# Edge stage of a graph layer: gathers written out into five buffers, the squared length inside VectorE's sum, a zero score column in place of two small operations

### Which function is being tuned?

```python
r = edge_vector / (norm(edge_vector) + 1e-12); sh1 = sqrt(3) * r
x0, x1 = split(atom_feature)                        # 64 scalars, 64 vectors of 3
s0, s1 = lin(x0[src], x1[src], ls0, ls1)
h0, h1 = fctp(s0, s1, sh1, t1_00, t1_11, t1_01, t1_10)
h0, h1 = lin(h0, h1, lh0, lh1)
sc = leaky_relu(h0) @ lsc * INV_MUL                 # 64 scores of an edge
full = concatenate([sc, zeros(edges, 192)])         # and 192 scores that are zero
act = softmax(full)
o0, o1 = fctp(h0, h1, sh1, t2_00, t2_11, t2_01, t2_10)
msgs = act * concatenate([o0, o1.reshape(-1, 192)])
agg = segment_sum(msgs, dst)
return atom_feature + agg
```

### Which lines change?

GpSimd's 100 turns are written out without a loop; each gather reads its row numbers straight from `src_i`, so ScalarE's copies to `stage` and the small addition on `scr` go. `G` has `GB` = 5 buffers, and the loops of the other engines hold 10 turns instead of 4. GpSimd's multiplication by `s2` goes; VectorE's one addition that makes `o0` becomes four operations, one for each tile, that multiply and add. The score weights change sign and get a 65th column of zeros; VectorE's minimum over 65 columns is then the bias of the exponentials (`scale=-1.0`), without the negation that followed the maximum, and the 65th exponential is `en`, which ScalarE made in an operation of its own. The weighted exponentials go to a buffer of their own, `ew`.

```diff
-UN = 4
+UN = 10
+GB = 5
+SC0 = 65
...
-                e.tensor_scalar_mul(k["LSC2"][0:64, :], k["LSC2"][0:64, :], C)
-                e.tensor_scalar_mul(k["LSC2"][64:128, :], k["LSC2"][64:128, :], -C).then_inc(ev3, 1)
+                e.memset(k["LSC2"][:, 64:SC0], 0.0)
+                e.tensor_scalar_mul(k["LSC2"][0:64, 0:64], k["LSC2"][0:64, 0:64], -C)
+                e.tensor_scalar_mul(k["LSC2"][64:128, 0:64], k["LSC2"][64:128, 0:64], C).then_inc(ev3, 1)
...
-        G = m.sb("G", [P, UN, GT, T0W])
+        G = m.sb("G", [P, GB, GT, T0W])
...
-        ex = m.sb("ex", [P, GT, 64])
+        ex = m.sb("ex", [P, GT, SC0])
+        ew = m.sb("ew", [P, GT, 64])
+        en = ex[:, :, 64]
...
-                    q = G[:, b, :, 448:512]
-                    e.tensor_tensor(q, q, cols(k["s2"], g * GT, GT).unsqueeze(2).to_broadcast([P, GT, 64]), ALU.mult).then_inc(q_ok, 1)
-
-
-                gathers(e, scr, scr_ok, staged, landed, d["tab0"], lambda b, j: G[:, b, j, :], stage,
-                        lambda g: [(uv_ok, g - UN + 1), (o0_ok, g - UN + 1), (xt_ps, g - UN + 1)],
-                        after=lambda g, b: None if isinstance(g, int) and g == 0 else direct(g - 1, (b - 1) % UN))
-                direct(NG - 1, (NG - 1) % UN)
+                for g in range(NG):
+                    b = g % GB
+                    wait(e, uv_ok, g - GB + 1)
+                    wait(e, o0_ok, g - GB + 1)
+                    wait(e, xt_ps, g - GB + 1)
+                    for j in range(GT):
+                        e.indirect_dma_start(out=G[:, b, j, :], out_offset=None, in_=d["tab0"],
+                                             in_offset=bass.IndirectOffsetOnAxis(ap=cols(k["src_i"], g * GT + j, 1), axis=0)
+                                             ).then_inc(landed[b], 16)
+                    if g > 0:
+                        direct(g - 1)
+                direct(NG - 1)
...
-                    sc = ps_s[:, 0:GT * 64].rearrange("p (t c) -> p t c", t=GT)
-                    e.tensor_reduce(mx[:, :], sc, AX.X, ALU.max).then_inc(mx_ok, 1)
-                    e.wait_ge(mx_ok, g + 1)
-                    wait(e, en_ok, g)
                     wait(e, ex_ok, g)
-                    e.tensor_scalar(nm[:, :], mx[:, :], -1.0, 0.0, ALU.mult, ALU.min).then_inc(nm_ok, 1)
+                    sc = ps_s[:, 0:GT * SC0].rearrange("p (t c) -> p t c", t=GT)
+                    e.tensor_reduce(nm[:, :], sc, AX.X, ALU.min).then_inc(nm_ok, 1)
...
-                    e.tensor_tensor(o0[:, :, :], four(ps_p)[:, :, 0:64], G[:, b, :, 448:512], ALU.add).then_inc(o0_ok, 1)
+                    for t in range(GT):
+                        x = e.scalar_tensor_tensor(o0[:, t, :], G[:, b % GB, t, 448:512], cols(k["s2"], g * GT + t, 1), four(ps_p)[:, t, 0:64],
+                                                   ALU.mult, ALU.add)
+                    x.then_inc(o0_ok, 1)
...
-                        x = e.activation(ex[:, t, :], ps_s[:, t * 64:(t + 1) * 64], ACT.Exp, bias=nm[:, t:t + 1],
+                        x = e.activation(ex[:, t, :], ps_s[:, t * SC0:(t + 1) * SC0], ACT.Exp, bias=nm[:, t:t + 1], scale=-1.0,
                                          accum_out=zs[:, t:t + 1])
                     x.then_inc(ex_ok, 1)
-                    e.activation(en[:, :], nm[:, :], ACT.Exp).then_inc(en_ok, 1)
...
-                        if not last:
-                            stage_sources(e, k, stage, g + UN, b, it + 1, landed, staged)
```

More of the change, by code:

```diff
@@ L333, in _ @@
                     e.dma_start(w[:, i, :], d[n]).then_inc(w_in, 16)
-                e.dma_start(k["LSC2"][0:64, :], d["lsc"]).then_inc(w_in, 16)
-                e.dma_start(k["LSC2"][64:128, :], d["lsc"]).then_inc(w_in, 16)
+                e.dma_start(k["LSC2"][0:64, 0:64], d["lsc"]).then_inc(w_in, 16)
+                e.dma_start(k["LSC2"][64:128, 0:64], d["lsc"]).then_inc(w_in, 16)
                 e.wait_ge(w_in, 14 * 16)
@@ L622, in one_hots @@
                            cols(k["dstep"], blk * GT, GT).unsqueeze(2).to_broadcast([P, GT, P]), ALU.is_equal)
[L625 to L653, removed]
 def edges0(nc, d, k):
@@ L659, in edges0 @@
         m = Mem(nc, ctx, "edges0")
-        G = m.sb("G", [P, UN, GT, T0W])
-        stage = m.sb("stage", [P, UN, GT], I32)
-        scr = m.sb("scr", [P, 2])
+        G = m.sb("G", [P, GB, GT, T0W])
         ring = m.sb("ring", [P, RING, A])
@@ L667, in edges0 @@
         HT = m.sb("HT", [P, 2, GT * P])
-        mx = m.sb("mx", [P, GT])
         nm = m.sb("nm", [P, GT])
-        ex = m.sb("ex", [P, GT, 64])
-        en, zs, z, rz, enr = (m.sb(n, [P, GT]) for n in ("en", "zs", "z", "rz", "enr"))
+        ex = m.sb("ex", [P, GT, SC0])
+        ew = m.sb("ew", [P, GT, 64])
+        en = ex[:, :, 64]
+        zs, z, rz, enr = (m.sb(n, [P, GT]) for n in ("zs", "z", "rz", "enr"))
         rr = m.sb("rr", [P, GT, 3])
@@ L682, in edges0 @@
         S = m.sem
[L683 to L689, removed]
+        landed = [S(f"landed{i}") for i in range(GB)]
+        xm_ok, xs_ok, xr_ok, xt_ps, xt_sb, h_ps, h_sb, p_ps, sc_ps = (S(n) for n in (
+            "xm_ok", "xs_ok", "xr_ok", "xt_ps", "xt_sb", "h_ps", "h_sb", "p_ps", "sc_ps"))
+        nm_ok, ex_ok, z_ok, rz_ok, enr_ok, rr_ok, o0_ok, uv_ok, ud_ok, m0_ok, m1_ok = (S(n) for n in (
+            "nm_ok", "ex_ok", "z_ok", "rz_ok", "enr_ok", "rr_ok", "o0_ok", "uv_ok", "ud_ok", "m0_ok", "m1_ok"))
+        hot_ok, sum_ps, acc_ok, w_ok = (S(n) for n in ("hot_ok", "sum_ps", "acc_ok", "w_ok"))
         acc = k["acc0"]
@@ L695, in _, with direct @@
             def _(e):
-                def direct(g, b):
+                def direct(g):
                     e.wait_ge(xm_ok, g + 1)
                     wait(e, xr_ok, g)
-                    e.tensor_tensor(xs[:, :, :], xm[:, b % 2, :, 0, :], xm[:, b % 2, :, 1, :], ALU.add).then_inc(xs_ok, 1)
+                    e.tensor_tensor(xs[:, :, :], xm[:, g % 2, :, 0, :], xm[:, g % 2, :, 1, :], ALU.add).then_inc(xs_ok, 1)
                     e.wait_ge(xs_ok, g + 1)
-                    e.tensor_tensor(G[:, b, :, 64:128], xs[:, :, :], xm[:, b % 2, :, 2, :], ALU.add).then_inc(xr_ok, 1)
-                    q = G[:, b, :, 448:512]
-                    e.tensor_tensor(q, q, cols(k["s2"], g * GT, GT).unsqueeze(2).to_broadcast([P, GT, 64]), ALU.mult).then_inc(q_ok, 1)
-                gathers(e, scr, scr_ok, staged, landed, d["tab0"], lambda b, j: G[:, b, j, :], stage,
-                        lambda g: [(uv_ok, g - UN + 1), (o0_ok, g - UN + 1), (xt_ps, g - UN + 1)],
-                        after=lambda g, b: None if isinstance(g, int) and g == 0 else direct(g - 1, (b - 1) % UN))
-                direct(NG - 1, (NG - 1) % UN)
+                    e.tensor_tensor(G[:, g % GB, :, 64:128], xs[:, :, :], xm[:, g % 2, :, 2, :], ALU.add).then_inc(xr_ok, 1)
+                for g in range(NG):
[10 more added lines that the diff above has]
+                direct(NG - 1)
             @block.vector
@@ L718, in turn @@
                 def turn(g, b, it):
-                    e.wait_ge(landed[b], (it + 1) * 16 * GT)
-                    x1 = G[:, b, :, 64:256].rearrange("p t (m u) -> p t m u", m=3)
+                    e.wait_ge(landed[b % GB], (it * (UN // GB) + b // GB + 1) * 16 * GT)
+                    x1 = G[:, b % GB, :, 64:256].rearrange("p t (m u) -> p t m u", m=3)
                     r = tiles(k["r"], g * GT, GT).unsqueeze(3).to_broadcast([P, GT, 3, 64])
@@ L728, in largest @@
                     e.wait_ge(sc_ps, g + 1)
-                    wait(e, nm_ok, g)
-                    sc = ps_s[:, 0:GT * 64].rearrange("p (t c) -> p t c", t=GT)
-                    e.tensor_reduce(mx[:, :], sc, AX.X, ALU.max).then_inc(mx_ok, 1)
-                    e.wait_ge(mx_ok, g + 1)
-                    wait(e, en_ok, g)
                     wait(e, ex_ok, g)
-                    e.tensor_scalar(nm[:, :], mx[:, :], -1.0, 0.0, ALU.mult, ALU.min).then_inc(nm_ok, 1)
+                    sc = ps_s[:, 0:GT * SC0].rearrange("p (t c) -> p t c", t=GT)
+                    e.tensor_reduce(nm[:, :], sc, AX.X, ALU.min).then_inc(nm_ok, 1)
                 def weights(g, between):
-                    e.wait_ge(en_ok, g + 1)
                     e.wait_ge(ex_ok, g + 1)
                     wait(e, rz_ok, g)
-                    e.scalar_tensor_tensor(z[:, :], en[:, :], 192.0, zs[:, :], ALU.mult, ALU.add).then_inc(z_ok, 1)
+                    e.scalar_tensor_tensor(z[:, :], en, 191.0, zs[:, :], ALU.mult, ALU.add).then_inc(z_ok, 1)
                     e.wait_ge(z_ok, g + 1)
@@ L748, in weights @@
                     wait(e, m1_ok, g)
-                    e.tensor_tensor(enr[:, :], en[:, :], rz[:, :], ALU.mult).then_inc(enr_ok, 1)
+                    e.tensor_tensor(enr[:, :], en, rz[:, :], ALU.mult).then_inc(enr_ok, 1)
                     between()
@@ L760, in scalar_sum @@
                     e.wait_ge(p_ps, g + 1)
-                    e.wait_ge(q_ok, g + 1)
                     wait(e, m0_ok, g)
```

(24 more changed lines are left out.)

### What does the profiler show before the change?

The page is one execution under the profiler, slowest core; times in us unless marked ns, Lnnn a source line. Parts: engine busy times, 40 slices in busy tenths (PEclk is TensorE's granted clock), DMA queues, the critical chain, the costliest instruction groups (busy, mean ns, idle before and its releaser), DMA issues. The chain is left out here.

```text
span 2402.3 us, 36385 instructions
## 1 busy us (share of the span) xinstructions
PE 1694.8 (71%) x7792; PEld 1249.5 (52%) x7793; DVE 1633.7 (68%) x3786; ACT 1111.0 (46%) x4075; POOL 1240.2 (52%) x1422
## 2 busy tenths in 40 slices
PE   2186776777777777707876777777777776428997
PEld 1174665665666666504454444444444443327997
DVE  4436888888887878838357888888888887642222
ACT  0035777777777767503233333333333331423443
POOL 0008888888787787300036555555555551262444
PEclk9556889888888878958899899998999998558999
DMA  2654444444444444252346445555555543436884
GB/s 79 163 176 140 131 133 134 126 132 130 126 135 127 126 128 128 51 167 69 131 133 178 140 141 142 143 142 143 143 143 143 146 140 91 145 104 177 206 210 133
DMA packets 154233, 328.92 MB, mean 137 GB/s; under 512 B 20811, under 2 KB 78444, under 8 KB 153990
## 3 DMA queue, kind: packets, MB, share of 16 engines
q0 software_dynamic: 76384, 228.92, 35.0%
q1 hardware_dynamic: 49862, 70.98, 9.3%
q10 hardware_dynamic: 27872, 27.71, 4.2%
HBM read 267.62 MB, written 61.00 MB: 137 GB/s over the span
## 5 line engine op out<-in xcount | busy, mean ns | idle before, releaser
L1321 POOL DMA_INDIRECT att_G<-vq,k_src_s x424 | 427.2, 1008 | 425.1 <-PE att_ps_a L1482 212.1
L643 POOL DMA_INDIRECT edges_G<-tab,edges_stage x400 | 419.1, 1048 | 119.8 <-issue 109.3
L1482 PE MATMUL att_ps_a<-att_G,k_X 128*128 128x264 f32 x848 | 315.2, 502 | 133.3 <-DVE att_G L1396 73.2
L1482 PEld LDWEIGHTS att_ps_a<-att_G,k_X 128*128 128x128 f32 x848 | 158.4, 225 | 281.5 <-DVE l_acc L1406 159.4
L1406 DVE TENSOR_TENSOR l_acc<-l_acc,att_ps_a 128x264 f32 x424 | 181.1, 427 | 99.9 <-PE att_ps_a L1482 74.5
L1514 ACT ACTIVATE att_hotT<-att_ps_t 128x512 f32<-128x512 f32 x106 | 62.6, 591 | 403.0 <-PE att_ps_t L1439 403.0
L839 PEld LDWEIGHTS edges_ps_a<-edges_ring,edges_hot 128*128 128x128 f32 x848 | 179.1, 214 | 102.8 <-issue 81.9
L839 PE MATMUL edges_ps_a<-edges_ring,edges_hot 128*128 x848 | 225.9, 412 | 4.7 <-DVE l_acc L791 4.7
L847 PE MATMUL edges_ps_x<-k_ident,edges_G 128*128 128x128 f32 x400 | 80.1, 334 | 200.7 <-POOL edges_G L702 200.7
L1447 PE MATMUL att_ps_k<-l_K,att_hotT 128*128 x848 | 210.8, 392 | 6.3 <-DVE att_G L1338 5.9
L791 DVE TENSOR_TENSOR l_acc<-l_acc,edges_ps_a 128x256 f32 x424 | 175.2, 413 | 33.4 <-DVE l_acc L791 18.9
(11 more groups left out here) (367 smaller groups left out, 3654.1 us busy)
## 6 DMA issues: line engine op xcount, KB each, us to landing
l_acc<-in_W SPq DMA_DIRECT2D x56, 512.0 KB
xg<-blanks_zeros ACTq DMA_DIRECT2D x8, 3354.0 KB, 28.3
l_acc<-xg SPq DMA_DIRECT2D x56, 129.0 KB, 3.9
att_G<-vq,k_src_s POOLq DMA_INDIRECT x424, 3.7
tab<-nodes_row SPq DMA_DIRECT2D x25, 256.0 KB, 2.0
edges_G<-tab,edges_stage POOLq DMA_INDIRECT x400, 3.6
vq<-qkv_row SPq DMA_DIRECT2D x25, 256.0 KB, 2.0
l_W<-in_W SPq DMA_DIRECT2D x1, 4096.0 KB, 16.8
```

Source lines behind the costliest of these rows:

```text
L643: e.indirect_dma_start(out=buffer(b, j), out_offset=None, in_=table, in_offset=bass.IndirectOffsetOnAxis(ap=stage[:, b, j:j + 1], axis=0)) ...
L1321: e.indirect_dma_start(out=G[:, (g % NB) * GT + j, :], out_offset=None, in_=d["vq"], in_offset=bass.IndirectOffsetOnAxis(ap=k["src_s"][:, ...
L1482: e.matmul(ps_a[s % 2][:, 0:A], hot[:, g % 12, j, :], G[:, (g % NB) * GT + j, 0:A], start=True, stop=True).then_inc(sum_ps, 1)
```

### What were the times without the change?

| | |
|---|---|
| median of 3 runs | 2395.8 us (2395.34 to 2396.25) |
| the profiled execution | 2404.03 us, span 2402.3 us |
| TensorE busy | 1694.8 us, 71% |
| VectorE busy | 1633.7 us, 68% |
| GpSimd busy | 1240.2 us, 52% |
| ScalarE busy | 1111.0 us, 46% |
| gathers of the edge stage (line 643) | 400, 419.1 us busy, 119.8 us idle before them |

### Faster or slower?

Change in run time: -0.32%.

The changed kernel takes 2394.35 us (median of 20 runs, 2388.59 to 2396.18) against 2401.42 us (20 runs, 2389.20 to 2411.04) of the kernel before, measured beside it: ratio 0.9968, 95% interval 0.9953 to 0.9982. That is 7 us faster, where 93 us were forecast. All that the change takes away from GpSimd is gone, and the stage is hardly shorter: from VectorE's first operation of turn 10 to that of turn 95 a turn takes 8.05 us on average, and took 8.08 before.

A forecast was written before the change was run, and what follows sets the result against it. GpSimd was taken to bound the first layer's edge stage at 8.04 us a turn; the change removes 1.08, VectorE takes back a little, leaving 0.93 over 100 turns, 93 us: 2303 us, range 2282 to 2342.

The forecast's parts named there:

- VectorE ends near where it was, 6.3 to 6.6 us, with short semaphore waits on top: Edge stage, first layer: VectorE, 6.6 us busy a turn, stays close behind GpSimd and takes back a little gain.
- The four operations: VectorE's sum making `o0`: at most 0.22 us and at least 0.16 each, 0.64 to 0.88 in all, replacing 0.42.
- the removed negation: VectorE's small negation in the edge stage: its loss was counted as 0.52 us saved a turn.
- Gathers, their gaps and the two additions stay, about 7.0 us a turn: GpSimd's edge-stage turn, 8.04 us before, after losing 1.08 us for the multiplication, carrying addition and wait.
- The named way to a miss: GpSimd's gathers, written out, held up 1 us a turn by longer program: about 2400 us, not faster; slower 0.04, same 0.04.
- The fifth buffer "matters little": Gather buffers of the edge stage: a fifth matters little where GpSimd is itself the pace; no size given.

### Why the forecast of 2303 us missed: VectorE took over as the pace

The forecast was that GpSimd sets the pace of the edge stage, that the change takes 1.08 us a turn from it, and that 0.93 us of that, 93 us over 100 turns, would show, as VectorE takes back a little; 2394.35 us were measured, 7 us less than before.

**Right: what bounded the kernel before, and what GpSimd can do when nothing holds it up.** GpSimd's own work and issue gaps filled all of its time before. Relieved, it can do a turn in 7.1 us, close to the forecast 7.0. This is shown by a kernel that has the change but no loops in the edge stage and one addition instead of four multiply-and-add operations on VectorE (the multiplication by the squared length is left out of it): it took 2303.33 us, its turn was 7.11 us, and GpSimd was again without a wait for VectorE. That this is also the forecast time is partly luck, as the forecast kernel has that multiplication.

**Wrong: "VectorE ends near where it was, 6.3 to 6.6 us, with short semaphore waits on top".** This is the step that failed. VectorE became the engine that all others wait for. An ordinary turn of the changed kernel alternates between about 7.35 and 8.05 us, 7.70 on average, and every tenth takes about 12 us. VectorE's busy time rose from 329 to 354 us of 400, and of the rest only 0.6 us is a wait for another engine. Three terms were missing or mis-sized:

- *The four operations.* The estimate was 0.64 to 0.88 us for the four in place of 0.42. The timeline shows them in 0.84 to 0.96 us, 0.85 on average; one takes 0.27 us and they overlap a little. The size was inside the estimate, but it was booked against slack that wasn't there. With the one addition alone put back (the multiplication left out) the kernel took 2353.51 us, 41 us less.
- *The blocking moved.* The forecast took the whole 0.52 us of the removed negation as a saving. In the trace before, that operation took 0.17 us in the 18 turns where it did not overlap an addition of GpSimd, and 0.57 us in the 82 where it did. The blocking did not go with it: it fell on the two small operations of the softmax's sum, 0.16 us before, now 0.75 and 0.55 us. That is 0.59 + 0.39 us more, while the negation (0.35 us of blocking) and the weighting (0.65 to 0.42 us) were freed of 0.58: a net loss of about 0.4 us a turn. With GpSimd's additions cut to 4 columns both operations took 0.16 us and the kernel 2300.03 us, 94 us less; that takes away all that they blocked of VectorE, not only what the change added, and work of GpSimd too.
- *The loops.* The forecast did not look at `UN` going from 4 to 10 at all. Each jump back of VectorE's loop of ten turns stops it for 3.8 to 5.0 us, seven times, 31 us in all. With loops of 20 turns two stops were left and 17.5 us were saved, with loops of 4 turns (and four buffers) no long stop and 36.5 us, and without loops none and 42 us; the last two also change a little else.

**Also wrong: "Gathers, their gaps and the two additions stay, about 7.0 us a turn".** In the changed kernel this was off by half a microsecond. Leaving out its wait for VectorE, GpSimd took 7.5 us a turn: its gathers took 1141 ns where they had taken 1050, its first addition 1047 where it had taken 795. The blocking works both ways, and the two engines stood so close that each lengthened the other's operations. So even without that wait about half of the forecast gain would have been missing, by an estimate from these numbers.

**The main cause** of the small gain is thus that VectorE, not GpSimd, sets the pace of the changed stage, where GpSimd waits 30.0 of 400 us for it: its four-part sum and the stops of its ten-turn loop. Taking these two away took 91 us off and brought the time to 2303.33 us. That the blocking shifted is shown by the traces; how much of the loss it alone would explain is not separated, since it depends on where the two engines stand to each other. With loops of 4 turns the weighting was the longest of the blocked operations (0.69 us, not 0.42); in the kernel of 2303.33 us it was the product of the edge's direction and the weight (0.72 us, not 0.16).

**The named way to a miss was on the wrong engine.** The forecast's rival was that GpSimd's gathers, written out, would be held up by a longer program by 1 us a turn. GpSimd's gaps between gathers stayed at 0.30 us. The hold-up came at the jumps back of the engines that kept loops, and writing out those as well removed it.

**The fifth buffer "matters little".** This stays open. With five buffers GpSimd waited for none; with four buffers and four-turn loops, a turn of 7.6 us, it waited 40.3 us of 400 for ScalarE to be done with one. No run changed the number of buffers alone, so what that wait cost is not shown.

### What carries over to other kernels?

Before work is moved from the engine that sets the pace to the next one, work out the next one's turn with everything it gets, waits between its own operations included, and not only its busy time: here 6.6 us busy looked like 1.4 us of room, and 7.1 us busy made an ordinary turn of 7.7. When an operation in a trace is longer than others of its size, ask whom it was blocked by; removing it may save only its own part: here the block fell on the operations that then stood there. A change of a loop's unrolling is a change of its own: look at the engine's first operation after each jump back.

### What did the runs show of the hardware that was not expected?

- A jump back cost VectorE 3.8 to 5.0 us with a body of ten turns, 4.06 and 4.21 us with twenty, and at most 1.04 us named "issue" with four. Between 260 and 930 us, all within the edge stage, the instruction queues moved 58 packets in the changed kernel, 6 in the one with loops of four turns and none in the kernel before. In each of the seven stops a packet of 8 KB ended 2.5 to 2.7 us before VectorE's next operation, and another ended within 0.5 us of that operation's start. The kernel written out without loops moved 75 packets in the same stretch, and VectorE stopped for 0.3 us at most. The Trainium skill, "Runtime: NRT & Kernel Launch", section "Instruction fetch mechanics", says that prefetch is sequential and that a taken branch to a page outside a small window has to fetch it first; the trace agrees in that only the long bodies stop, with packets at each stop, and the kernel written out does not. The profile does not say for which engine a packet is.
- Where an operation of VectorE reads two operands in SBUF, it and GpSimd's additions wait for each other to the end: the sum of the softmax, four values in each partition, takes 0.75 us and ends 0.02 to 0.03 us after GpSimd's addition, and GpSimd's addition takes 1.37 instead of 0.74 us when it begins while VectorE adds up the vector messages (768 values in each partition). VectorE's reciprocal, with one operand, takes 0.18 us with and without an addition beside it. The Trainium skill, "SBUF — State Buffer", section "SBUF: two separate sides", calls the port pair of the two an exclusive lock, which also a VectorE operation with two SBUF inputs takes part in; the trace agrees, with these numbers.
